# Products in groups of 32 output rows, an own end for the last head pair, and the output projection in blocks of 128 rows

### What does this kernel compute?

```python
def _L0_conv_ref(x, qkv_w, proj_w, proj_b):
    xt = x.reshape(B, C, N).transpose(0, 2, 1)
    qkv = jnp.einsum('bnc,oc->bno', xt, qkv_w)
    qkv = qkv.reshape(B, N, 3, NUM_HEAD, DIM_HEAD).transpose(2, 0, 3, 1, 4)
    q, k, v = (qkv[0], qkv[1], qkv[2])
    attn = jnp.einsum('bhnd,bhmd->bhnm', q, k) * SCALE
    attn = jax.nn.softmax(attn, axis=-1)
    out = jnp.einsum('bhnm,bhmd->bhnd', attn, v)
    out = out.transpose(0, 2, 1, 3).reshape(B, N, C)
    out = jnp.einsum('bnc,oc->bno', out, proj_w) + proj_b
    return out.transpose(0, 2, 1).reshape(B, C, H, W)
...
x = x + _L0_conv_ref(_gn(x), L0_conv_qkv_w, L0_conv_proj_w, L0_conv_proj_b)
```

### Which lines change?

Every fp16 product that had up to 128 output rows is issued as one weight load and matmul for each 32 of them, each into its own 32 partitions of the same bank (in_groups). The output projection has three blocks instead of four: rows 0 to 127 for the first and second half of the columns, and rows 128 to 191 for both halves, one under the other. The residual x_res is laid out in the same way and is loaded and stored in three transfers. The products of the sums are spread over two places of their slot. The last head pair of the last image leaves the common path: its sums are taken in five rounds, one from the pair sums and four from probs itself, straight into the layout that the division wants; DVE inverts and divides; and the projection of the last image is made in three banks of scores_ps from the parts already moved and, for the last head pair, from heads_hi and heads_lo where they lie.

```diff
-PROJ_SLOTS = (16, 17, 20, 22)
+PROJ_SLOTS = (17, 20, 22)
...
+        def y_rows(j):
+
+
+            yield out[j, 0:P, :], x[j, 0:P, :], x_res[:, 0:2, :].rearrange("p h n -> p (h n)")
+            for half in range(HALVES):
+                n = slice(HALF * half, HALF * (half + 1))
+                yield out[j, P:C, n], x[j, P:C, n], x_res[CB * half:CB * (half + 1), 2, :]
...
+            def in_groups(to, weights, moving, start, stop):
+
+                for at in range(0, weights.shape[-1], D):
+                    last = pe.matmul(to[at:at + D, :], weights[:, at:at + D], moving, start=start, stop=stop)
+                return last
...
-                pe.matmul(max_ps[:, bank, :], q_stack[0:STACK, par, h, P * tile:P * (tile + 1)],
+                in_groups(max_ps[:, bank, :], q_stack[0:STACK, par, h, P * tile:P * (tile + 1)],
                           k_stack[0:STACK, par, h, HALF * half:HALF * (half + 1)],
-                          start=True, stop=True).then_inc(max_filled[bank], 1)
+                          True, True).then_inc(max_filled[bank], 1)
+
+            def project(to, i, weights, halves, start, stop):
+
+
+                if i < HALVES:
+                    return in_groups(to[:, :], weights[:, 0:P], halves[i], start, stop)
+                for half in range(HALVES):
+                    last = in_groups(to[CB * half:CB * (half + 1), :], weights[:, P:C], halves[half], start, stop)
+                return last
...
-                    pe.matmul(to, xhat_a_hi[:, par, n], w_hi[:, 0, o], start=True, stop=False)
-                    pe.matmul(to, xhat_a_hi[:, par, n], w_lo[:, 0, o], start=False, stop=False)
-                    pe.matmul(to, xhat_a_lo[:, par, n], w_hi[:, 0, o], start=False, stop=False)
-                    pe.matmul(to, xhat_b[:, par, n], w_hi[:, 1, o], start=False, stop=False)
-                    second = pe.matmul(to, xhat_b[:, par, n], w_lo[:, 1, o], start=False, stop=True)
+                    in_groups(to, xhat_a_hi[:, par, n], w_hi[:, 0, o], True, False)
+                    in_groups(to, xhat_a_hi[:, par, n], w_lo[:, 0, o], False, False)
+                    in_groups(to, xhat_a_lo[:, par, n], w_hi[:, 0, o], False, False)
+                    in_groups(to, xhat_b[:, par, n], w_hi[:, 1, o], False, False)
+                    second = in_groups(to, xhat_b[:, par, n], w_lo[:, 1, o], False, True)
                     last = second if part == 1 else None
                 elif kind == "proj":
 
-                    t, half = divmod(i, 2)
                     if i == 0 and part == 0:
                         pe.wait_ge(attn_moved, MOVE * ATTN_MOVES * PAIRS * st.b)
-                    o, n = slice(OM * t, OM * (t + 1)), slice(HALF * half, HALF * (half + 1))
-                    last = product(part, extra_ps[0:OM, :], wp_hi[:, :, o], wp_lo[:, :, o], attn_a_hi[:, n],
-                                   attn_a_lo[:, n], attn_b[:, n])
-                elif kind == "sums" and part == 0:
-
-                    pe.wait_ge(pairs_added, READY[-1] * (PAIRS * st.summed(i) + i + 1))
-                    for q in range(QUAD_AT, PAIRS_A_HEAD):
+                    for term in (range(3), range(3, 5))[part]:
+                        w, t, attn = ((wp_hi, 0, attn_a_hi), (wp_lo, 0, attn_a_hi), (wp_hi, 0, attn_a_lo),
+                                      (wp_hi, 1, attn_b), (wp_lo, 1, attn_b))[term]
+                        second = project(extra_ps, i, w[:, t, :], (attn[:, 0:HALF], attn[:, HALF:N]),
+                                         term == 0, term == 4)
+                    last = second if part == 1 else None
+                elif kind == "sums":
+
+                    if part == 0:
+                        pe.wait_ge(pairs_added, READY[-1] * (PAIRS * st.summed(i) + i + 1))
+                    for q in ((QUAD_AT,), range(QUAD_AT + 1, PAIRS_A_HEAD))[part]:
                         for half in range(HALVES):
                             for a in range(2):
                                 at = D * (2 * half + a)
                                 last = pe.matmul(extra_ps[at:at + D, :], ones[:, 0:D],
                                                  prob_pairs[:, a, q, HALF * half:HALF * (half + 1)],
                                                  start=(q == QUAD_AT), stop=(q == PAIRS_A_HEAD - 1))
+                    last = last if part == 1 else None
...
-                    pe.matmul(to, hi[:, 0, :], a_hi, start=True, stop=False)
-                    pe.matmul(to, lo[:, 0, :], a_hi, start=False, stop=False)
-                    pe.matmul(to, hi[:, 0, :], a_lo, start=False, stop=False)
+                    in_groups(to, hi[:, 0, :], a_hi, True, False)
+                    in_groups(to, lo[:, 0, :], a_hi, False, False)
+                    in_groups(to, hi[:, 0, :], a_lo, False, False)
                     return None
-                pe.matmul(to, hi[:, 1, :], b, start=False, stop=False)
-                return pe.matmul(to, lo[:, 1, :], b, start=False, stop=True)
+                in_groups(to, hi[:, 1, :], b, False, False)
+                return in_groups(to, lo[:, 1, :], b, False, True)
...
-                pe.matmul(scores_ps[:, u_bank(s, u), :],
+                in_groups(scores_ps[:, u_bank(s, u), :],
                           k_stack[0:SHIFTED, st.parity, h, P * tile:P * (tile + 1)],
                           q_stack[0:SHIFTED, st.parity, h, HALF * half:HALF * (half + 1)],
-                          start=True, stop=True).then_inc(scores_ready, 1)
+                          True, True).then_inc(scores_ready, 1)
...
+            pe.wait_ge(extra_freed, extras)
+            pe.wait_ge(pairs_added, READY[-1] * LAST + READY[QUAD_AT])
+            for n in range(RING + 1):
+                for half in range(HALVES):
+                    for a in range(2):
+                        at, cols = D * (2 * half + a), slice(HALF * half, HALF * (half + 1))
+                        summed = prob_pairs[:, a, QUAD_AT, cols] if n == 0 else probs[:, a, n - 1, cols]
+                        last = pe.matmul(extra_ps[at:at + D, :], ones[:, 0:D], summed, start=(n == 0), stop=(n == RING))
+            last.then_inc(extra_filled, 1)
+
+            pe.wait_ge(attn_moved, MOVE * ATTN_MOVES * LAST)
+            for i in range(BLOCKS):
+                for w, attn in ((wp_hi, attn_a_hi), (wp_lo, attn_a_hi), (wp_hi, attn_a_lo)):
+                    project(scores_ps[:, i, :], i, w[:, 0, :], (attn[:, 0:HALF], attn[:, HALF:N]),
+                            w is wp_hi and attn is attn_a_hi, False)
+
+            pe.wait_ge(heads_hi_ready, LAST + 1)
+            pe.wait_ge(heads_lo_ready, LAST + 1)
+            for i in range(BLOCKS):
+                for w, part in ((wp_hi, heads_hi), (wp_lo, heads_hi), (wp_hi, heads_lo)):
+                    for half in range(HALVES):
+                        rows = slice(CB * half, CB * (half + 1))
+                        if i in (half, HALVES):
+                            to, o = ((scores_ps[:, i, :], slice(0, P)) if i < HALVES else
+                                     (scores_ps[rows, i, :], slice(P, C)))
+                            last = in_groups(to, w[rows, 1, o], part[rows, :], False, part is heads_lo)
+                last.then_inc(last_projected, 1)
...
+                    k, q = PAIRS * st.b + s // TILES, s % TILES // PAIR
+                    if st.attend and s % PAIR == 1 and not (k == LAST and q > QUAD_AT):
...
+            dve.wait_ge(divided, LAST)
+            dve.wait_ge(extra_filled, extras + 1)
+            nc.vector.reciprocal(inv_sb[:, :], extra_ps[:, :]).then_inc(inverted, 1)
+            dve.wait_ge(heads_done, TILES * (LAST + 1))
+            dve.wait_ge(heads_lo_ready, LAST)
+            dve.wait_ge(inverted, LAST + 1)
+            nc.vector.tensor_tensor(heads_out[:, :], heads_ps[:, :], inv_sb[:, :], ALU.mult).then_inc(divided, 1)
+            dve.wait_ge(attn_moved, MOVE * ATTN_MOVES * LAST)
+            dve.wait_ge(heads_hi_ready, LAST + 1)
+            nc.vector.tensor_tensor(heads_lo[:, :], heads_out[:, :], heads_hi[:, :],
+                                    ALU.subtract).then_inc(heads_lo_ready, 1)
+            dve.wait_ge(res_biased, 2 * BATCH)
+            for i in range(BLOCKS):
+                dve.wait_ge(last_projected, i + 1)
+                nc.vector.scalar_tensor_tensor(out=x_res[:, i, :], in0=scores_ps[:, i, :],
+                                               scalar=proj_unscale[:, 0:1], in1=x_res[:, i, :],
+                                               op0=ALU.mult, op1=ALU.add).then_inc(y_ready, 1)
...
+                sp.wait_ge(y_ready, half + 1)
+                sp.dma_start(out[BATCH - 1, 0:P, HALF * half:HALF * (half + 1)],
+                             x_res[:, half, :]).then_inc(y_stored, MOVE)
+            sp.wait_ge(y_ready, BLOCKS)
+            for half in range(HALVES):
+                sp.dma_start(out[BATCH - 1, P:C, HALF * half:HALF * (half + 1)],
```

(66 more changed lines are left out.)

### What does the profiler show before the change?

How to read it: one execution, slowest core, us unless ns; L and a number is a source line. 1 busy time by engine, 2 the same in 40 slices (tenths; PEclk the granted TensorE clock), 3 DMA queues, 4 the chain that set the end, 5 groups by cost and what they waited for, 6 DMA issues and landing times.

```text
span 1586.9 us, 24547 instructions
## 1 busy us (share of the span) xinstructions
PE 1494.0 (94%) x8800; PEld 515.2 (32%) x8800; DVE 1165.1 (73%) x2022; ACT 1197.4 (75%) x2001; POOL 1318.7 (83%) x645
## 2 busy tenths in 40 slices
PE   3799999999999999999999999999999999999972
PEld 1233333333333333333333333333333333333220
DVE  4887877887787788778778877877887787877600
ACT  2277887978788797878879787887978787776850
POOL 4168988989899898989989898998989898888980
PEclk9799999999999999999999999999999999999995
DMA  3422161604325161522526152252515033241112
GB/s 102 80 38 65 42 108 36 120 23 104 58 61 108 50 105 37 100 49 65 104 54 104 44 93 45 71 99 54 108 42 93 17 82 61 55 83 39 35 48 60
DMA packets 86106, 108.87 MB, mean 69 GB/s; under 512 B 38240, under 2 KB 50912, under 8 KB 85984
## 3 DMA queue, kind: packets, MB, share of 16 engines
q1 hardware_dynamic: 85984, 107.30, 32.5%
HBM read 42.98 MB, written 13.15 MB: 35 GB/s over the span
## 4 chain that ended last, share of the span: by engine, by line
PE 68%; ACT 9%; DMA 8%; POOL 5%; SPq 4%; DVE 3%; issue 3%; POOLq 0%; DVEq 0%; ACTq 0%
PE heads_ps L615 17%; PE max_ps L524 16%; PE scores_ps L600 15%; PE extra_ps L574 6%; DMA sums_spread<-sums_sb 6%; ACT probs L729 5%; PE extra_ps L583 3%; POOL prob_pairs L793 3%; SPq L416 2%; PE extra_ps L587 2%; PE extra_ps L588 2%; PE extra_ps L585 2%; PE extra_ps L584 2%; POOL prob_pairs L799 1%; ACT xhat_a_hi L692 1%
## 5 line engine op out<-in xcount | busy, mean ns | idle before, releaser
L892 DVE TENSOR_REDUCE half_max<-max_ps 128x1 f32<-128x512 f32 x1536 | 984.3, 684 | 283.2 <-PE max_ps L524 272.8
L729 ACT ACTIVATE probs<-scores_ps,exp_scale 128x512 f32<-128x512 f32 x1536 | 974.7, 698 | 283.8 <-PE scores_ps L600 273.7
L793 POOL TENSOR_TENSOR prob_pairs<-probs 128x1024 f32<-128x1024 f32 x384 | 896.1, 2358 | 164.6 <-ACT probs L729 164.0
L524 PE MATMUL max_ps<-k_stack,q_stack 96*128 96x512 f16 x1536 | 588.7, 384 | 9.6 <-DVE half_max L892 4.8
L600 PE MATMUL scores_ps<-q_stack,k_stack 98*128 98x512 f16 x1536 | 582.5, 381 | 9.3 <-ACT probs L729 7.5
L615 PE MATMUL heads_ps<-probs,v_sb 128*32 128x512 f32 x3072 | 410.0, 606 | 1.7 <-ACT probs L729 0.8
L524 PEld LDWEIGHTS max_ps<-k_stack,q_stack 96*128 96x128 f16 x1536 | 150.4, 98 | 279.9 <-issue 105.9
L799 POOL TENSOR_TENSOR prob_pairs<-prob_pairs 128x1024 f32<-128x1024 f32 x96 | 224.1, 2355 | 0.0
L600 PEld LDWEIGHTS scores_ps<-q_stack,k_stack 98*128 98x128 f16 x1536 | 150.3, 98 | 180.1 <-ACT probs L729 39.6
L574 PE MATMUL extra_ps<-prob_pairs,ones 128*32 128x512 f32 x1152 | 134.3, 599 | 5.8 <-POOL prob_pairs L793 5.8
L615 PEld LDWEIGHTS heads_ps<-probs,v_sb 128*32 128x32 f32 x3072 | 61.0, 108 | 151.7 <-issue 130.2
(11 more groups left out here) (118 smaller groups left out, 926.1 us busy)
## 6 DMA issues: line engine op xcount, KB each, us to landing
q_stack<-qk_hi SPq DMA_DIRECT2D x96, 128.0 KB, 4.2
k_stack<-qk_hi SPq DMA_DIRECT2D x96, 128.0 KB, 5.7
inv_sb<-inv_rows SPq DMA_DIRECT2D x48, 256.0 KB
x_res<-x SPq DMA_DIRECT2D x16, 768.0 KB, 5.4
out<-x_res SPq DMA_DIRECT2D x16, 768.0 KB, 4.9
x_sb<-x SPq DMA_DIRECT2D x16, 512.0 KB, 6.6
x_sb<-x SPq DMA_DIRECT2D x32, 256.0 KB, 7.9
q_stack<-qk_lo SPq DMA_DIRECT2D x48, 128.0 KB, 4.4
```

Of the source, the lines that this page charges most:

```text
L524: pe.matmul(max_ps[:, bank, :], q_stack[0:STACK, par, h, P * tile:P * (tile + 1)], k_stack[0:STACK, par, h, HALF * half:HALF * (half + 1)] ...
L729: nc.scalar.activation(probs[:, a, s % RING, HALF * half:HALF * (half + 1)], scores_ps[:, u_bank(s, u), :], ACT.Exp, scale=exp_scale[:, 0: ...
L793: nc.gpsimd.tensor_tensor(prob_pairs[:, a, q, :], probs[:, a, (s - 1) % RING, :], probs[:, a, s % RING, :], ALU.add).then_inc(pairs_added, 1)
L892: nc.vector.tensor_reduce(half_max[:, a, tile, half:half + 1], max_ps[:, bank, :], AX_X, ALU.max).then_inc(max_read[bank], 1)
```

### What were the times without the change?

| what | value |
|---|---|
| median of 3 runs | 1589.49 us (1588.39 to 1589.64) |
| profiled execution | 1588.74 us |
| its span, first to last instruction | 1586.9 us |
| granted TensorE clock, mean | 0.979 |
| PE busy | 1494.0 us (94%), 8800 matmuls |
| PEld busy | 515.2 us (32%), 8800 weight loads |
| DVE busy | 1165.1 us (73%) |
| ACT busy | 1197.4 us (75%) |
| POOL busy | 1318.7 us (83%) |
| DMA, 16 engines | 108.87 MB moved, mean 69 GB/s |

### What was expected?

It took the matmul array (PE, busy 99.13 of 100 us) as the limit; 100 - 15 + 18 - 10 + 28 = 121 us, so 1589 - 121 = 1468, said as 1475 us for small frictions, range 1440 to 1555.

### Faster or slower?

Change in run time: -4.2%.

The changed kernel takes 1522.11 us, the median of four runs (1514.58 to 1529.11), against 1588.94 us before: a ratio of 0.9579, 95% interval 0.9527 to 0.9631, or 67 us less. Its own runs spread over 14.5 us, those of the kernel before over 1.5 us.

A forecast was written before the change was run, and what follows sets the result against it.

The forecast's parts named there:

- going between full-width and 32-row products costs 0.26 us a slot: In each of 384 slots, 0.13 + 0.13 us surplus around the heads' 32-column products, which nearly uniform 32-column width removes.
- 384 slots give back 100 us: Over the matmul slots: groups of four still take 0.22 us, so the surplus goes, 384 x 0.26 = 100 us.
- GpSimd costs 10 us: In the steady part: POOL then stands near 96% of the span, so 10 us is given back for waits on it.
- the value products cost 15 us: In the 64 value slots: 192-column products get four instructions for one of some 0.08 us, taking 15 us off the gain.
- the prediction's strongest way to slower: On PE: about 21,900 load and matmul pairs; at 0.078 us each PE needs 1,710 us, kernel about 1750; slower 0.10.
- the projection in three blocks instead of four gives 18 us: In the output projection: one block fewer saves 16 x 5 x 0.22 = 18 us.
- the end gives 28 us: After the last heads: no round trip for the sums; steps of 4.3, 3, 4, 1, 5 us against 48, with some waits.

### Why was the prediction right in direction and range, and too high in gain?

The forecast was 1475 us, in a range of 1440 to 1555, with 0.87 for faster. Measured were 1522 us. The gain is 67 us, and 114 were forecast. In what follows PE is TensorE, DVE is VectorE, and a slot is one of the 24 parts into which the work of an image is cut, some of them with an extra piece of work such as value or projection products.

**The main cause of the measured gain.** Two parts of the change make it. Issuing each fp16 product as a group of 32-row products, so that PE hardly ever changes between products of two widths, is worth 38 us: with whole products put back in the changed kernel it takes 1560.3 us instead of 1522.1. The own end of the last head pair is worth 26 us: from the start of the last heads products to the end of the span it takes 23.2 us instead of 49.4, and 22.8 with the whole products, so that this part doesn't come from the groups. The sums of that pair no longer go through DMA and back; before, PE sat idle for 20.3 us in one piece until the last head pair was divided and moved. What each step of the new end brings wasn't separated.

**That going between full-width and 32-row products costs 0.26 us a slot, and that groups save it: right.** In a slot without an extra and without a wait the time fell from 2.85 to 2.60 us, in slot 8 with value products from 3.67 to 3.43, in slot 2 with the sums from 5.42 to 5.18. Eight heads products fell from 0.99 to 0.86 us in the chain of waits, and the product behind them from 0.35 to 0.22. The Trainium skill, "TensorEngine Tiling (Array Packing)", under Key Properties, says that changing the tiling mode, not just the tile, drains TensorE; the trace agrees, with 0.13 us on either side. The transposition was left as it was and kept the surplus on both sides: with it made by an ordinary 16-row product, the next group started 0.87 us behind the start of the heads products instead of 1.17, and slot 13 fell from 3.00 to 2.74 us. Of the 0.30 us some 0.12 are the transposition's own time, which runs beside the next group as a product. The two other slots with a transposition fell by 0.03 and 0.16 us alone: groups for the row maxima start 0.34 to 0.37 us behind the scores there, the pace that slot 23 has below.

**That 384 slots give back 100 us: this step failed.** The sum took a saving of every slot as a saving of the kernel, because PE was busy 99 of 100 us. Of the 121 us summed up, 93 were to come out of the slots (100 - 15 + 18 - 10); 44 did, 41.3 in the first fourteen images and 2.5 in the last two. Ten of the 24 slots kept their 0.25 us, and the others met the next limit at once. At 0.25 us for each slot and 1.09 us for the five products that the projection no longer has, an image would be 7.1 us shorter; measured were 2.85. The missing 4.2 us, against each slot's time before less those, lie in slot 14 (0.93), slot 7 (0.55), slot 23 (0.43), the three slots with a transposition (0.79 together), slots 4 and 15 (0.30 each), slot 9 (0.26), slot 16 (0.22), and some smaller ones. Over the first fourteen images that is nearly 60 us. What stands behind them differs:

- A single bank, extra_ps, goes from PE to its reader and back. In slot 7 the value products wait until ScalarE's cast and DVE's subtraction of the slot before have read it, 14 times about 0.5 us, 7.6 us in all where it was 2.3. The reader's time doesn't shrink with PE's. Slot 4 has the same wait: in image 5 the subtraction ends at 539.38 us and the next product into the bank starts at 539.44. PE's waits between 100 and 1440 us, in the kernel before and the changed one:

```profile
PE extra_ps L553 <- DVE qk_lo L928: 2.3, 14, 0.2
```

```profile
PE extra_ps L536 <- DVE qk_lo L999: 7.6, 14, 0.5
```

- In slot 14 the way is longer: an 8 KB transfer of the sums lands 10.6 us after its issue (in the one image looked at), DVE's list has a reciprocal that waits for it, and the reading of the shift rows (the transposed row maxima) that frees the bank stands behind the reciprocal. PE waits 13.6 us for it, before 5.6. With the reciprocal moved behind the reading, this wait was gone, and 9 us of others had grown; the kernel took 1512.3 us, and the kernel before gained 5 us by the same move.
- In slot 15 the scores wait for the shift rows' own transfer, 6.4 us in all against 1.6. SyncE, which issues the transfers, does so behind moves that wait for GpSimd's heads_lo: with less work for GpSimd that wait went, and slot 15 fell from 4.02 to 3.69.
- In slot 23 the chain of waits shows groups for the row maxima at 0.34 to 0.38 us instead of 0.22. They go to the banks of max_ps that DVE's reductions have to give free, and DVE is behind: it comes out of slot 22 with the statistics of a coming image and the reading of the projection, and works without a pause through slots 23 and 0, ten reductions in 6.15 us. The kernel itself has the other cases: in images 1 to 12 slot 23 takes 3.05 us, in images 13 and 14, which have no statistics to take, 2.78, and in image 0, which has no projection to read, 2.61. In image 5, whose slot 23 begins at 609.8 us, DVE's timeline reads:

```profile
609.80 0.73 DVE L992 SCALAR_TENSOR_TENSOR x_res<-extra_ps,proj_unscale,x_res 128x512 f32<-128x512 f32 x1
610.46 6.15 DVE L965 TENSOR_REDUCE half_max<-max_ps 128x1 f32<-128x512 f32 x10
```

- Slot 9 takes 3.34 us as it took 3.33: in image 5 PE waits there 0.42 us for ScalarE, which has a normalisation between the probabilities, and the kernel before waits at the same place. PE didn't set its length before, either.

**That GpSimd costs 10 us: too small.** It was thought of as a share of the span, 96% (87% in the event), spread evenly. The limit is uneven. In the last two images PE has fewer query, key and value products (220 instead of 280 in the one, none in the other), so it is ready sooner, while GpSimd has its additions as ever; the stretch took 167.3 us before and 164.8 after, though its 48 slots promise 12 us, so some 10 us stayed away there. With GpSimd's second-level additions (a pair sum added to the one before it) cut there alone, the stretch took 150.6 us and the kernel 1507.8: GpSimd is the limit there, and those additions cost 14 us. With all of them cut, the kernel took 1495.2 us; of the 13 us more, the profiled executions show 5, in the first fourteen images.

**That the value products cost 15 us: wrong, they cost nothing.** Slot 8, with ten value groups of 192 columns, lasts 0.83 us longer than a slot without (3.43 - 2.60); that is 40 pairs of a weight load and a matmul in 0.83 us, 0.021 us for one. With that the prediction's strongest way to slower falls, too, that 22,000 pairs would hold PE up by their issue: it needed 0.078 us a pair. The 0.107 us that it took from a row as the shortest known was the time of the array and not of the issue, and its own 0.08 us for a 192-column product, one pair, was already shorter.

**That the projection in three blocks instead of four gives 18 us: about right, but only together with the groups.** With whole products put back, slot 16, which lost its block, fell by 1.00 us an image, 15 us over the fifteen images in which the loop has a projection; with groups by 1.12, so that half of the groups' own 0.25 was lost there. Without the groups nothing of it is left, since the sums in two places of their slot and the block of two 64-row halves bring 1.04 us into each image, for further changes of width as I read it: with whole products the fourteen first images took 1281.8 us, before the change 1281.9.

**That the end gives 28 us: right, with 26.2.** The sum had 20 us for the new end, 17.3 for its work and the rest for waits; it took 23.2. The reciprocal of 128 x 512 alone took 3.36 us, where 3 were put down for all of the division and the split, and the last products began only when the parts of the head pair before had been moved, 6.87 us after PE's last work. The old end was 49.4 us by the same count; the forecast's 48 started at the reading of the heads, 1.1 us later, and its 1582.15 is where the last store is issued, 4.7 us ahead of the end. The products of the last projection ran at the lower level of PE's clock (granted 0.50 from 1505 to 1510 us), 0.42 us a group, and took 6 us, from 1505.4 to 1511.4, where 4 were put down.

**What stays open.** The effects don't add up cleanly. The reciprocal's move and the transposition by product take 10 and 8 us off the median, but their intervals overlap that of the changed kernel, whose runs spread over 14.5 us. So the 38 us of the groups are known to within some 7 us, half of that spread. Why these runs spread so much more than before wasn't tried. Slot 14, behind the 8 KB transfer, takes from 3.43 to 8.03 us in images 1 to 13 of the profiled execution, where it took 3.67 to 4.94 before; that transfers land at changing times is a likely reason, only argued.

### What carries over to other kernels?

Where 32-row and full-width matmuls alternate, look in the chain for a product that takes 0.1 us longer behind such a change, and make all of them one width; the transposition acted like a full-width one here. Then take an engine that is busy 99% for what it is, the limit as long as nothing else is within reach: before pricing a saving per slot, read for each kind of slot what the other engines' lists need in it, and price the stretches in which that engine has less work (the last images here) on their own. A wait that stands ahead of something urgent in an engine's list costs little only as long as the pace is slow (5.6 us here before the change, 13.6 after it).

### What did the runs show of the hardware that I had not expected?

- 22,044 pairs of weight load and matmul, 2.5 times as many, cost no time by their issue: 0.021 us a pair in slot 8, and four 32-row products of 512 columns take the 0.22 us of one 128-row product.
- A 16-row product of 128 columns ran beside the next group, which started 0.01 us after it; as a transpose, with the same shape, it started 0.97 us instead of 0.86 after the heads products, and the next group 0.20 us behind it.
- A wait of 2.8 us was followed by products at the lower of the two clock levels. In the timeline of the changed kernel, behind the wait that ended at 845.28:

```profile
846.06 0.64 PE L536 MATMUL max_ps<-k_stack,q_stack 96*32 96x512 f16 x4
846.48 0.64 PE L536 MATMUL scores_ps<-q_stack,k_stack 98*32 98x512 f16 x4
...
848.82 0.39 PE L536 MATMUL scores_ps<-q_stack,k_stack 98*32 98x512 f16 x4
849.04 0.39 PE L536 MATMUL max_ps<-k_stack,q_stack 96*32 96x512 f16 x4
```

A group takes 0.42 us until about 848.6 and 0.22 after it. The granted clock is 0.50 between 845.3 and 848.5 us (1.2 GHz) and 1.00 before the wait and behind 849 (2.4 GHz). So this wait cost more than its length: some 3.4 us went by at half the speed, 1.7 us by my estimate. The Trainium skill, "TensorE: Matmul & The Clock Gate", under "Wait — 56ns, not 53.3ns?", has the spacing of 512-column products as exactly N / 1.2 GHz while the array is cold and N / 2.4 GHz and some 2.5 ns once it is warm, 427 and 216 ns; the trace agrees, with 0.42 and 0.22.
